# Second attention of a two-layer vision tower: distance weights summed in PSUM, exponential behind the transposition

**Profile.** One profiled execution on the slowest core, in us unless ns is written; L12 is line 12 of the kernel. 1 busy time (PEld: TensorE's weight loads), 2 busy tenths in 40 slices (PEclk: granted clock), 3 DMA queues, 4 the chain that ended last, 5 costly groups with the idle time before them and its releaser, 6 DMA issues.

```text
span 72.9 us, 1144 instructions; the slowest of 8 cores (70.4 to 72.9 us)
## 1 busy us (share of the span) xinstructions
PE 56.3 (77%) x409; PEld 32.0 (44%) x413; DVE 37.0 (51%) x127; ACT 28.8 (39%) x60; POOL 18.5 (25%) x36
## 2 busy tenths in 40 slices
PE   5996797979998994494919697986945689879940
PEld 2332243965566541451304534835502157428620
DVE  0000268640229179786997462870429996161620
ACT  5200012062079119669468411046700489254110
POOL 7980080000000899499300003000003600000000
PEclk9999999975555599999999999999999999999999
DMA  0998998999987111000000000004532000000001
GB/s 5 268 154 198 341 220 177 304 440 390 348 289 272 63 52 39 15 4 0 0 0 0 9 0 0 0 0 125 139 109 67 0 0 9 0 0 0 0 0 40
DMA packets 3379, 7.43 MB, mean 102 GB/s; under 512 B 365, under 2 KB 1405, under 8 KB 3246
## 3 DMA queue, kind: packets, MB, share of 16 engines
q1 hardware_dynamic: 3168, 6.97, 32.2%
q10 hardware_dynamic: 206, 0.40, 1.9%
HBM read 6.51 MB, written 0.86 MB: 101 GB/s over the span
## 4 chain that ended last, share of the span: by engine, by line
PE 28%; DVE 25%; DMA 20%; SPq 7%; ACT 6%; POOL 6%; issue 4%; DVEq 0%
DMA qkv_sb<-in_qkv_w 13%; SPq L235 7%; PE psum L357 5%; PE psum L305 5%; DMA distance_scores<-qr_sb 4%; POOL tap_before L702 3%; DMA rel<-distance_scores 3%; POOL w_sb L696 3%; PE psum L386 2%; DVE sc L926 2%; DVE stats L730 2%; ACT L550 2%; PE psum L445 2%; DVE sc L917 2%; DVE xn L813 2%
## 5 line engine op out<-in xcount | busy, mean ns | idle before, releaser
L305 PE MATMUL psum<-const-float32-0.0 128*128 128x512 bf16 x93 | 25.1, 408 | 4.2 <-DVE sc L917 1.9
L305 PEld LDWEIGHTS psum<-const-float32-0.0 128*128 128x128 bf16 x97 | 9.7, 107 | 14.3 <-issue 3.1
L550 ACT ACT_TABLE_LOAD x6 | 7.7, 1283 | 1.5 <-PEq L1055 0.7
L538 ACT ACTIVATE std<-mv,eps_col 72x1 f32<-72x1 f32 x4 | 1.2, 294 | 15.6 <-DVE mv L731 15.6
L689 POOL TENSOR_SCALAR w_sb<-w_sb,winv 128x1024 f32<-128x1024 f32 x2 | 2.2, 1113 | 13.1 <-DVE winv L776 13.1
L325 PE MATMUL psum<-tokw_sb,x_sb 128*72 128x256 f32 x12 | 3.7, 435 | 1.1 <-DMA tokw_sb<-in_tok_w 1.1
L357 PE MATMUL psum<-qkv_sb,xs 128*100 128x256 f32 x8 | 4.1, 663 | 0.4 <-DMA qkv_sb<-in_qkv_w 0.4
L716 POOL TENSOR_TENSOR qt<-qr_sb,top 100x288 f32<-100x288 f32 x2 | 1.7, 894 | 10.2 <-DVE top L922 10.2
L745 DVE TENSOR_TENSOR pos_bias<-pos_sb 72x256 f32<-72x256 f32 x1 | 0.4, 421 | 7.4 <-DMA pos_sb<-in_pos 7.4
L325 PEld LDWEIGHTS psum<-tokw_sb,x_sb 128*72 128x72 f32 x12 | 1.6, 164 | 3.6 <-DMA tokw_sb<-in_tok_w 2.2
L708 POOL COPY x<-xf 128x216 f32<-128x216 f32 x2 | 0.7, 366 | 9.6 <-ACT xf L543 9.6
(11 more groups left out here) (166 smaller groups left out, 104.8 us busy)
## 6 DMA issues: line engine op xcount, KB each, us to landing
w_sb<-in_w SPq DMA_DIRECT2D x2, 512.0 KB, 9.6
w_sb<-in_w SPq DMA_DIRECT2D x1, 1024.0 KB, 12.7
qkv_sb<-in_qkv_w SPq DMA_DIRECT2D x1, 768.0 KB, 13.9
tokw_sb<-in_tok_w SPq DMA_DIRECT2D x2, 256.0 KB, 3.9
qkv_sb<-in_qkv_w SPq DMA_DIRECT2D x1, 512.0 KB, 6.5
o_sb<-in_o_w SPq DMA_DIRECT2D x2, 256.0 KB, 14.0
ffn_sb<-in_ffn_w SPq DMA_DIRECT2D x1, 392.0 KB, 11.5
tokw_sb<-in_tok_w SPq DMA_DIRECT2D x2, 128.0 KB, 5.2
```

Of the source, the lines that this page charges most:

```text
L305: pe.matmul(bank(b), zero.to_broadcast([P, P]), zero.to_broadcast([P, 512]), start=True, stop=True, skip_group_check=True)
L550: nc.scalar.activation(scratch[:, n:n + 1], eps_col[:, :], func)
```

**Timings so far.**

| | us |
|---|---|
| median of 3 runs (lowest, highest) | 74.72 (74.38, 80.29) |
| the profiled execution | 74.67 |
| its slowest core, first to last instruction | 72.9 |
| its fastest core | 70.4 |
| busy: TensorE, VectorE, ScalarE, GpSimd | 56.3, 37.0, 28.8, 18.5 |

**Computes.**

```python
def _L1_attn_ref(x, w_q, w_k, w_v, w_o, rel_emb):
    ...
    q = _apply_rotary_interleave(q, cos, sin)
    k = _apply_rotary_interleave(k, cos, sin)
    q = q / sqrt(DIM_PER_HEAD)
    scores = jnp.einsum('bhqd,bhkd->bhqk', q, k)
    rel_idx = jnp.clip(pos[None, :] - pos[:, None], -MAX_REL_POS, MAX_REL_POS) + MAX_REL_POS
    rel = rel_emb[rel_idx]
    scores = scores + jnp.einsum('bhqd,qkd->bhqk', q, rel)
    scores = jnp.where(causal[None, None], scores, NEG_INF)
    attn = jax.nn.softmax(scores, axis=-1)
    ctx = jnp.einsum('bhqk,bhkd->bhqd', attn, v)
    ctx = ctx + jnp.einsum('bhqk,qkd->bhqd', attn, rel)
    out = ctx.transpose(0, 2, 1, 3).reshape(B, L, MODEL_DIM) @ w_o.T
    return out
```

**Change tried.**

- Distance products: eight products of 32 rows by 72 columns (one head pair each) instead of two of 288; each pair's bank is copied by itself, two by ScalarE and two by VectorE. Stores go with 112 rows instead of 100.
- Rotations take both chunks in one instruction.
- Key scores: the two halves use the same four banks one after the other, and each half's copy is split between ScalarE and VectorE.
- The distance terms are computed a second time, head by head, into banks 4 and 5, and there TensorE adds the negated maximum and the reloaded key scores by products with a (negated) identity; ScalarE takes the exponential straight from these banks. GpSimd's subtraction and VectorE's addition are gone.
- Shifted scores are transposed first, and the exponential is taken on the way out of PSUM. The softmax sums are products of the transposed weights with a mask.

```diff
...
+        def pair_distances(j):
+            return bank(4 + j)[0:ROWS, 0:2 * KD * L].rearrange("p (c r n) -> p c r n", c=KD, n=2)
+        def pair_columns(j):
+            return qr_sb[0:ROWS].rearrange("p r (c h) -> p c r h", c=KD)[:, :, :, 2 * j:2 * j + 2]
...
-            sp.wait_ge(sem("qr_ready"), KD)
-            sp.dma_start(scratch_rows(y_dram, 0, ZROW, ROWS, L * H), qr_sb[0:ROWS].rearrange("p r h -> p (r h)")).then_inc(sem("qr_stored"), 16)
+            sp.wait_ge(sem("qr_ready"), PAIRS)
+            sp.dma_start(scratch_rows(y_dram, 0, ZROW, STORED, L * H), qr_sb[0:STORED].rearrange("p r h -> p (r h)")).then_inc(sem("qr_stored"), 16)
...
-            keep_clock(4, WARM_NORM)
+            for b in range(WARM_NORM):
+                keep_clock(4 + b % 4, 1)
...
-                    feature_product("qk1_full", BANK_QK1[a][c], 0, qkv1_sb, a * D + c * P, [xf[2][:, k, :] for k in range(KD)])
-            pe.wait_ge(sem("relblock_ready"), 1)
-            for c in range(KD):
-                pe.wait_ge(sem("q1_ready"), c + 1)
-                pe.matmul(bank(6 + c)[0:ROWS, 0:L * HC], q1_s[:, c].rearrange("p i s -> p (i s)")[:, 0:ROWS], rel_block[:, :, :],
-                          start=True, stop=True, skip_group_check=True).then_inc(sem("qr_full"), 1)
-            for c in range(KD):
-                pe.wait_ge(sem("k1_ready"), c + 1)
-                if c == 1:
-                    pe.wait_ge(sem("qr_ready"), KD)
+                    feature_product("qk1_full", BANK_QK1[a], c * TOK, qkv1_sb, a * D + c * P, [xf[2][:, k, :] for k in range(KD)])
+            pe.wait_ge(sem("relblock_ready"), 2)
+            pe.wait_ge(sem("q1_ready"), 1)
+            queries = [q1_s[:, c].rearrange("p i s -> p (i s)")[:, 0:ROWS] for c in range(KD)]
+            for c in range(KD):
                 for j in range(PAIRS):
                     r = slice(32 * j, 32 * j + 32)
-                    for i in range(NI):
-                        last = pe.matmul(bank(4 * c + j)[slot(i), 0:2 * L], q1_s[r, c, i, 0:L], k1_eo[r, c, :, img(i)],
+                    last = pe.matmul(bank(4 + j)[0:ROWS, c * 2 * L:(c + 1) * 2 * L], queries[c][r], rel_pair[r].rearrange("p r n -> p (r n)"),
+                                     start=True, stop=True, skip_group_check=True)
+            last.then_inc(sem("qr_full"), 1)
+            pe.wait_ge(sem("k1_ready"), 2)
+            for c in range(KD):
+                if c == 1:
+                    pe.wait_ge(sem("s_ready"), 2)
+                for j in range(PAIRS):
+                    r = slice(32 * j, 32 * j + 32)
+                    for i, out in enumerate((slice(0, SLOT), slice(SLOT, ROWS))):
+                        last = pe.matmul(bank(j)[out, 0:2 * L], q1_s[r, c, i, 0:out.stop - out.start], k1_eo[r, c, :, img(i)],
                                          start=True, stop=True, skip_group_check=True)
                 last.then_inc(sem("s1_full"), 1)
...
+            def key_distances(c):
+                return bank(4 + c)[0:ROWS, 0:HC * L].rearrange("p (h r) -> p h r", h=HC)
+            pe.wait_ge(sem("qr_ready"), 2)
+            for c in range(KD):
+                pe.matmul(key_distances(c), queries[c], rel_block[:, :, :], start=True, stop=False, skip_group_check=True)
             pe.wait_ge(sem("x3_ready"), 1)
-            pe.wait_ge(sem("s_ready"), 1)
+            pe.wait_ge(sem("s_ready"), 4)
             for i in range(NI):
                 for k in range(KD):
                     last = pe.matmul(bank(i)[0:G3, 0:D], x3[:, k, i, :], qkv1_sb[:, k, 2 * D:3 * D], start=(k == 0),
                                      stop=(k == KD - 1), skip_group_check=True)
                 last.then_inc(sem("v1_full"), 1)
-            pe.wait_ge(sem("s_ready"), KD)
-            keep_clock(5, WARM_REL)
-            pe.wait_ge(sem("ss_ready"), KD)
-            keep_clock(5, WARM_SOFTMAX)
-            def turn(n, b, c, src):
+            keep_clock(2, WARM_REL)
+            pe.wait_ge(sem("ss_ready"), 1)
+            keep_clock(2, 2)
...
+            def less_top(c):
+                pe.wait_ge(sem("top_ready"), c + 1)
+                pe.matmul(key_distances(c), neg_ident[0:ROWS, 0:ROWS],
+                          top[0:ROWS, c * HC:(c + 1) * HC].unsqueeze(2).to_broadcast([ROWS, HC, L]), start=False, stop=False,
+                          skip_group_check=True)
+            def add_keys(c):
+                pe.matmul(key_distances(c), square, zs[0:ROWS, :, c * HC:(c + 1) * HC].rearrange("p r h -> p h r"), start=False, stop=True,
+                          skip_group_check=True).then_inc(sem("z_full"), 1)
...
+            def weigh(ready, c, weights, values, first):
+                pe.wait_ge(sem(ready), 1 if weights is pstf else c + 1)
+                for n3, (a, z) in enumerate(SEL):
+                    k, w = (z - a) * L, slice((c * HC + a) * E, (c * HC + z) * E)
+                    for i in range(NI):
+                        last = pe.matmul(bank(3)[slot(i), w], weights[0:k, c, n3, slot(i)], values(i)[0:k, c * HC + a:c * HC + z, :],
+                                         start=(first and n3 == 0), stop=True, skip_group_check=True)
+                return last
+            def weight_sums(c):
+                for n3, (a, z) in enumerate(SEL):
+                    k = (z - a) * L
+                    for i in range(NI):
+                        last = pe.matmul(bank(2)[slot(i), c * HC + a:c * HC + z], ptf[0:k, c, n3, slot(i)], mask3[0:k, c * HC + a:c * HC + z],
+                                         start=(c == 0 and n3 == 0), stop=True, skip_group_check=True)
+                last.then_inc(sem("den1_full"), 1)
+            pe.wait_ge(sem("negident_ready"), 1)
+            less_top(0)
+            pe.wait_ge(sem("shift_ready"), 1)
+            turn("pt_full", 6, sc[:, 0:HC])
+            pe.wait_ge(sem("zs_in"), 16 * NI)
+            add_keys(0)
+            less_top(1)
+            add_keys(1)
+            pe.wait_ge(sem("shift_ready"), 2)
+            turn("pt_full", 7, sc[:, HC:H])
             pe.wait_ge(sem("v3_ready"), NI)
-            for c in range(KD):
-                pe.wait_ge(sem("ph_ready"), c + 1)
-                turn("pt_full", c, c, ph)
+            pe.wait_ge(sem("relvalue_ready"), 1)
+            weigh("pt_ready", 0, ptf, lambda i: v3[:, i], True)
+            weight_sums(0)
             for c in range(KD):
                 pe.wait_ge(sem("zh_ready"), c + 1)
-                turn("pst_full", 2 + c, c, zh)
-            def weigh(full, weights, values, first):
-                for c in range(KD):
-                    pe.wait_ge(sem(full), c + 1)
-                    for n3, (a, z) in enumerate(SEL):
-                        k, w = (z - a) * L, slice((c * HC + a) * E, (c * HC + z) * E)
-                        for i in range(NI):
-                            last = pe.matmul(bank(4)[slot(i), w], weights[0:k, c, n3, slot(i)], values(i)[0:k, c * HC + a:c * HC + z, :],
-                                             start=(first and c == 0 and n3 == 0), stop=True, skip_group_check=True)
-                return last
-            weigh("pt_ready", ptf, lambda i: v3[:, i], True)
-            pe.wait_ge(sem("relvalue_ready"), 1)
-            weigh("pst_ready", pstf, lambda i: rel_value, False).then_inc(sem("pv1_full"), 1)
+                turn("pst_full", c, zh[:, c * HC:(c + 1) * HC])
+            weigh("pt_ready", 1, ptf, lambda i: v3[:, i], False)
+            weight_sums(1)
+            weigh("pst0_ready", 0, pstf, lambda i: rel_value, False)
+            weigh("pst1_ready", 1, pstf, lambda i: rel_value, False).then_inc(sem("pv1_full"), 1)
...
             to_columns("xt2_full", 0, xf[2], "xf2_ready")
-            for c in range(KD):
-                act.wait_ge(sem("qr_full"), c + 1)
-                nc.scalar.copy(qr_sb[0:ROWS, :, c * HC:(c + 1) * HC], bank(6 + c)[0:ROWS, 0:L * HC].rearrange("p (r h) -> p r h", h=HC))\
-                  .then_inc(sem("qr_ready"), 1)
+            act.wait_ge(sem("edges_zeroed"), 2)
+            act.wait_ge(sem("qr_full"), 1)
+            for j in range(2):
+                nc.scalar.copy(pair_columns(j), pair_distances(j)).then_inc(sem("qr_ready"), 1)
             for c in range(KD):
                 act.wait_ge(sem("s1_full"), c + 1)
-                nc.scalar.copy(s_sb[0:ROWS, :, c * HC:(c + 1) * HC].rearrange("p k (j n) -> p j n k", n=2), pair_scores(c))\
-                  .then_inc(sem("s_ready"), 1)
+                nc.scalar.copy(half_pairs(s_sb, c, 0), half_scores(0)).then_inc(sem("s_ready"), 1)
             act.wait_ge(sem("z_filled"), 16)
-            act.wait_ge(sem("s_ready"), KD)
-            act.dma_start(scratch_rows(z_dram, (L - 1) * H, ZROW - H, ROWS, L * H), s_sb[0:ROWS].rearrange("p k h -> p (k h)"))\
+            act.wait_ge(sem("s_ready"), 4)
+            act.dma_start(scratch_rows(z_dram, (L - 1) * H, ZROW - H, STORED, L * H), s_sb[0:STORED].rearrange("p k h -> p (k h)"))\
                .then_inc(sem("s_stored"), 16)
...
```

(151 more changed lines are left out.)

**Predicted.** Bound by one chain over three engines and two DMA round trips, not a busy engine. 0.5 us in front, less up to 0.3, plus 0.2 to 0.4 behind: about 0.6 off 74.5, so 73.9 us, range 72.8 to 75.0.

**Effect.** The edit cost 3.6% of the run time.

The changed kernel takes 78.17 us (median; lowest 76.96) beside 74.55 us before, measured side by side: 1.036 times the time before, 95% interval 1.027 to 1.045. It is slower by about 2.7 us, where 0.6 us less was forecast.

What follows compares the result with a forecast made beforehand.

Steps and rivals of the forecast that it cites:

- The softmax starts when the distances land, and TensorE, at full speed, is off the path until then: Second attention: softmax starts only after distance products (1.19 us) are copied, stored (2.69 us) and loaded skewed (2.35 us); no engine-bound time.
- strongest way to the other side: Key product's 16-element stride or late key reload stretches TensorE's ordered chain by 1.5 to 2 us, giving 75.8 us; slower 0.07.
- Four added 288-column products, near 0.6 us each: Behind the distances' landing: four float32 products, near 0.6 us each, two behind the second half's maximum, replace VectorE's steps.
- this stride as a rival: Key product reading its operand every 16 elements could stretch TensorE's chain by 1.5 to 2 us, to 75.8 us; slower 0.07.
- VectorE's sum and slow shift leave the path: Behind the distances' landing: VectorE's sum (1.11 us) and slow shift (1.04 us, beside GpSimd's subtraction) no longer on the path.
- Distance store issued 0.5 us earlier: Ahead of the store: eight 72-column products at about 0.4 us, shared copies, fused rotation costing some 0.1 us; store about 0.5 us earlier.
- 112 rows count as nothing: Distance store: 112 rows instead of 100 priced at no time.
- Key scores stored 0.5 us later, up to 0.3 us lost to them: Key scores' store 0.5 us later, skewed reload issued about 54 us, landing near 56 us; add_keys(0) may wait, up to 0.3 us lost.
- Behind the distances' landing, 0 to 0.4 us less: New products, transpositions, exponentials and sums add to nearly what stood there before: between nothing and 0.4 us less.

**Why the prediction was wrong.**

**Main cause.** The two large distance products, part of TensorE's work, used to fill its wait for the keys. They were moved behind the key scores, so TensorE stood idle for 2.2 us; its granted clock fell from 1.00 to 0.50 there or just behind it, and the distance and value products that followed ran at half speed, on the path. Filling that idle time and the short gap between the halves of the key scores with zero products, and removing nothing, took the stretch from the first query product to the division from 19.76 us to 17.85 us (16.30 us before the change) and brought the distance products from 2.24 us back to 1.21 us, with the clock at 1.00 throughout on all eight cores. That is 1.91 us of the 3.46 us that the stretch lost. The Trainium skill (TensorE: Matmul & The Clock Gate, section "What's actually happening") says that the default clock is the lower one and activity releases the throttle. By that rule the trace agrees, with 0.50 behind the idle stretch and 1.00 with it filled.

Step by step:

- *The softmax starts when the distances land, and TensorE, at full speed, is off the path until then.* This is the step that failed. The sum had no term for what TensorE does between the key scores and the softmax: the distance products computed a second time were put at nothing, every product was priced from rows at full clock, and no question was put to the idle time that the reordering opens. With the value masks moved behind the softmax steps the distances were in use at 8.84 us after the first query product, but as changed the sum of scores and distance terms started at 12.08 us: VectorE masked the values first, and these came behind distance products of 2.24 us and value products of 2.8 us on TensorE (1.21 us and 1.89 us at full clock). The forecast's strongest way to the other side named the strided operand and the late key scores, not the clock.
- *Four added 288-column products, near 0.6 us each.* Mis-sized both ways: the product with the maximum took 0.49 us, the key product, which reads every 16th float32, 0.97 us, together 0.5 us more than forecast. When the key product read neighbouring elements instead (the wrong ones, as many), the time from its start to the division fell by 0.96 us; with the clock kept up as well the stretch fell from 17.85 to 16.90 us. The forecast named this stride as a rival, with no more than 0.07 on any slower outcome. The Trainium skill (Advanced Engine Details and Errata, section "SBUF Cachelines") puts a penalty on reads that touch a new 16-byte line each time. These reads step by 64 bytes, and 0.97 against 0.49 us agrees.
- *VectorE's sum and slow shift leave the path.* They did (1.11 us and 1.04 us), but the chain behind the scores was then TensorE's alone. Masking the values late let VectorE start its sum 3.2 us earlier and moved the division by 0.01 us.
- *Distance store issued 0.5 us earlier.* Wrong: 3.78 us after the first query product in both kernels. The fused rotation let the first distance product start 0.37 us later (2.45 against 2.08 us), not 0.1 us. The eight small products took 0.62 us, not 0.4 us, against 1.19 us before. The copies start only behind the last of the eight, while before the first half's copy ran under the second half's product.
- *112 rows count as nothing.* The store landed in 2.4 to 2.6 us instead of 2.68 to 2.77 us, though it is 252 KB and not 225 KB. The distances could be used 0.5 us earlier (8.84 us against 9.34 us), but the sum did not wait for them any more. No run took the row count alone, so that it did this is not shown.
- *Key scores stored 0.5 us later, up to 0.3 us lost to them.* The delay was mis-sized: their store is issued 1.9 us later at full clock (7.19 against 5.29 us) and 2.2 us later as changed. VectorE waits for the distance products and copies them before it turns the keys, and the second half of the scores waits for the first half's copies. As changed this hides behind TensorE. With the gap filled the key product waited about 0.25 us for the reload; that this is near the 0.3 us forecast is luck, as the sum itself started 0.5 us later than before the change (9.84 against 9.34 us). With the distance products in the gap, the masks late and TensorE's queue shortened, the wait was 1.34 us on one core, and the stretch stayed at 18.29 us.
- *Behind the distances' landing, 0 to 0.4 us less* (the forecast's total then counts 0.2 to 0.4 us). With clock and stride taken out, the start of the sum to the division took 7.06 us against 6.96 us, the 0.25 us of waiting for the reload among them. Without that wait it would be about 0.15 us less, an estimate from these figures.

The account of the 3.46 us: 1.91 us clock, 0.95 us stride, 0.50 us later start of the sum (it waits on VectorE behind the value masks, which wait for TensorE), 0.10 us from there to the division. The first two were measured together as well (16.90 us, where adding them up gives 16.9 us); the last 0.6 us is read from the traces and was not taken apart by a run. What of the 2.7 us of whole runs belongs to each cannot be said, as these scatter by about 1 us.

**What to carry to other kernels.**

When work is moved out of TensorE's wait, ask what is left in that wait: a queue of products that is priced at full speed can run at half behind an idle gap, and idle time that "costs nothing" then costs what follows it. Put zero products into the gap and look at the granted clock of the stretch before looking at instruction counts. Moving the real products there gave the clock back on five of eight cores only; gaps of 0.56 and 0.65 us behind them stayed open, and no run filled those as well. When an addition is moved into a matmul, price it by how its moving operand lies in memory: here 0.97 us strided and 0.49 us with neighbouring elements.

**What the runs showed of the hardware beyond what was expected.**

- TensorE stood idle for 2.2 us (busy 0.01 us) and then ran small 32-row products with a gap of 0.56 us between them (busy for 1.04 of 1.6 us). The granted clock fell to 0.50 on all eight cores, on three inside the idle stretch, on five as it ended or up to about 1.2 us behind it. On the slowest core it was back at about 54.8 us, after TensorE had been busy nearly without a break from 48.89 us on. With both gaps filled it stayed at 1.00 on all eight.
- The same kernel, in one execution, had the clock fall on some cores and not on others: with the distance products in the gap the value products took 1.95 us on five cores and 3.0 to 3.3 us on three.
- The strided moving operand (64 bytes from element to element) doubled a float32 product of 288 columns: 0.97 us against 0.49 us.
- A store of 112 rows (252 KB) landed in 2.4 to 2.6 us, one of 100 rows (225 KB) in 2.68 to 2.77 us, and the load behind it was in use sooner too (2.5 us from its issue against 2.8 us). No run here took the row count alone.
